# Score chunks of two head pairs issued together, odd chunks into slot 1 of the hidden-layer ring, odd second-layer groups behind both hidden groups

## The chip, the cores and the metric

The kernel runs on one core of one Trainium2 chip. The metric is the device time of one execution in microseconds, as the median of several runs. The engines that matter here are TensorE (PE, matmuls; PEld is its weight load), VectorE (DVE), ScalarE (ACT), GpSimd (POOL) and SyncE (SP, which issues DMAs). Each engine takes its instructions in the order in which they are written; semaphores tie the engines together.

## The reference, cut to what matters

```python
x  = L0_attn_x                       # (16, 512, 128)
xn = layernorm(x)
out = x + attention(xn) + ffn(xn)

# attention: 16 heads of 8, 8 blocks of 64 tokens. Block 0 of the queries sees all keys,
# block i >= 1 sees the keys of blocks i-1, i, i+1 (the last block: i-1, i)
att = einsum(q, k) / sqrt(8); p = softmax(att); out = einsum(p, v) @ Wo + bo

# ffn: 8 heads of 16, 16 experts, 2 chosen for each token and head
w = softmax(t @ expert_emb); topw, topi = top_k(w, 2)
hmid = gelu(einsum('td,edi->tei', t, W1) + b1)       # every expert, 64 wide
eo   = einsum('tei,eio->teo', hmid, W2) + b2
comb = (take(eo, topi) * topw).sum(axis=1); out = comb @ Wo + bo
```

## The kernel before, in words

All semaphores, buffers and orders are written out by hand. The program works through 16 batch entries of 512 tokens. Each entry has two phases: a **gelu phase**, in which the hidden layer of all experts of the FFN is made and, beside it, what attention needs first; and a **softmax phase**, in which the attention scores are made and go through the exponential on ACT. Gelu and softmax phases of successive entries are laid over one another: during the gelu phase of entry b+1 the rest of entry b's attention is finished and the projections of entry b+2 are made.

The gelu phase has 32 groups, `gi` = 0 to 31, in 16 pairs, `i` = 0 to 15 (`PAIRS`). For a group, `hidden(gi)` (line 916) issues 8 matmuls of 32 columns by 512 tokens into the PSUM buffer `ring`, slot `gi % 2` (two slots of two banks), and ACT applies gelu from that slot (line 553) into the SBUF ring `hid` of 8 groups, part of `arena`. PE waits for ACT's semaphore `hid_ready` before it writes the slot again. `second(n)` (line 925) multiplies pair n's hidden values by W2 into one bank, `u_bank` for even n and `g_bank` for odd n; it is called `LAG` = 3 pairs late. DVE takes the result of `second(n)` out in `gate_half(n)` (lines 711 to 718) and so frees the bank.

`score_chunks(i)` (line 889) makes plain scores of one head pair (g = i // 2) in two parts, even i: 12 matmuls into both banks of the PSUM buffer `chunks`, odd i: 8 matmuls into the same buffer. DVE takes their row maxima, `take_max(i)` (line 680), by which the softmax phase is later shifted. There is one buffer, so the chunks of pair i+1 wait for DVE's `take_max(i)` (semaphore `s_free`). These matmuls use 64x64 tiles of the array, all others around them have all rows and 32 or 128 columns.

`beside(i)` (line 1060) puts one more small job into most pairs, through `u_bank` or `g_bank`: turning o back (pairs 1 and 3, line 991), values (4, line 885), another turn (5, line 1000), the output projection (6, lines 1009 and 1010), the turn of the normalised input (7, line 851), three projections (8, 9, 10, line 860), a turn of maxima (11, line 910) and the routing logits (13, line 867). Odd pairs use `g_bank`, even pairs `u_bank`, and each job claims its bank only when the bank's last user is out. Pairs 0, 1 and 2 also hold parts of `attend(1)` (line 976).

In every pair PE's order is: hidden(2i), score_chunks(i), beside(i), second(i-3), hidden(2i+1). DVE's is: take_max(i), the DVE work of the beside job, gate_half(i-3). `uses_of_gelu` lists the uses of each PSUM buffer in PE's order; all engines count semaphore values from that list (classes `Uses` and `Count`).

## Time and profile before

| | before |
|---|---|
| median of 3 runs | 1095.39 us (1089.16 to 1101.37) |
| the profiled execution | 1094.1 us, span of its instructions 1092.0 us |
| mean granted TensorE clock | 0.997 |
| PE busy | 1003.1 us (92%), 18624 matmuls |
| DVE busy | 870.5 us (80%) |
| ACT busy | 797.0 us (73%) |
| POOL busy | 439.7 us (40%) |

Busy shares are means over the two kinds of phases, which have different limits. In a row of the trace the first number is the start in us from the start of the span, the second the duration; then come engine, line, operation, written buffer <- read buffers, shapes and the count of merged instructions, and in brackets how long the engine had been idle and what ended that. A row of several instructions lasts until the end of the last of them, and that end lies a little behind the start of what follows, because the engines overlap their instructions; distances between two starts are therefore the better measure of what work costs.

### The profile page before, as it was taken

How to read it: one execution, taken by the hardware profiler on the slowest of the kernel's cores; microseconds unless marked ns; L12 is line 12 of the kernel's file. 1: busy time of each engine (PE TensorE's matmuls, PEld its weight loads, DVE VectorE, ACT ScalarE, POOL GpSimd, SP SyncE). 2: the span in 40 equal slices, each digit the busy share in tenths (PEclk: the TensorE clock that was granted, in tenths of full speed). 3: DMA queues.
4: the chain of work that ended last, by engine and by line, in shares of the span. 5: the costliest groups of instructions: out<-in, count | busy, mean ns of one | idle time of the engine just before them, and what ended most of it. 6: DMA issues, size and time to landing. Idle time of an engine off the chain costs nothing.

```text
span 1092.0 us, 42038 instructions
## 1 busy us (share of the span) xinstructions
PE 1003.1 (92%) x18624; PEld 488.5 (45%) x18624; DVE 870.5 (80%) x1536; ACT 797.0 (73%) x882; POOL 439.7 (40%) x411
## 2 busy tenths in 40 slices
PE   1499999999999999999999999999999999999897
PEld 0134445454454544445444454544445354444534
DVE  8788888787978877887877888878797887888681
ACT  0378687786868768686786968768686886868684
POOL 4544172633517153261723517153261715426121
PEclk9999999999999999999999999999999999999999
DMA  1664827456483645738456482745738465572820
GB/s 59 133 127 92 177 45 169 92 121 141 84 167 60 152 101 113 159 59 169 80 116 135 87 167 56 162 95 116 152 68 170 71 142 107 109 159 49 172 51 21
DMA packets 114174, 123.01 MB, mean 113 GB/s; under 512 B 19053, under 2 KB 80877, under 8 KB 113886
## 3 DMA queue, kind: packets, MB, share of 16 engines
q1 hardware_dynamic: 113994, 120.33, 54.2%
q8 instruction: 147, 2.41, 0.9%
q14 instruction: 33, 0.27, 0.1%
HBM read 10.24 MB, written 4.19 MB: 13 GB/s over the span
## 4 chain that ended last, share of the span: by engine, by line
PE 62%; DVE 19%; ACT 12%; issue 3%; POOL 1%; SPq 1%; DMA 1%; ACTq 0%; POOLq 0%; DVEq 0%
PE ring L921 14%; ACT arena L538 9%; PE u_bank L934 7%; DVE part_max L685 6%; PE chunks L901 6%; PE g_bank L934 6%; PE u_bank L976 5%; DVE gated L717 4%; PE ring L960 4%; PE g_bank L976 4%; PE u_bank L860 3%; DVE v_dg L675 2%; PE chunks L946 2%; PE g_bank L867 2%; PE u_bank L1009 2%
## 5 line engine op out<-in xcount | busy, mean ns | idle before, releaser
L553 ACT ACTIVATE arena<-ring 128x1024 f32<-128x1024 f32 x512 | 498.3, 1022 | 244.5 <-PE ring L921 244.5
L459 POOL TENSOR_TENSOR gated<-gated 128x512 f32<-128x512 f32 x128 | 175.0, 1367 | 431.1 <-DVE gated L717 428.8
L685 DVE TENSOR_REDUCE part_max<-chunks 128x16 f32<-128x1024 f32 (+1 forms) x256 | 278.7, 1089 | 74.6 <-PE chunks L901 71.5
L921 PE MATMUL ring<-t_st,w_st 99*32 99x512 bf16 x4096 | 277.7, 383 | 0.0
L538 ACT ACTIVATE arena<-ring 128x1024 f32<-128x1024 f32 (+1 forms) x256 | 217.6, 929 | 6.0 <-PE ring L960 2.2
L921 PEld LDWEIGHTS ring<-t_st,w_st 99*32 99x32 bf16 x4096 | 113.2, 96 | 188.4 <-issue 97.5
L934 PE MATMUL g_bank<-arena,weights 128*32 128x512 f32 (+1 forms) x1152 | 139.1, 555 | 0.0
L934 PE MATMUL u_bank<-arena,weights 128*32 128x512 f32 x1024 | 137.1, 603 | 0.0
L960 PE MATMUL ring<-q_st,k_st 64*64 64x64 bf16 (+2 forms) x4096 | 107.1, 217 | 19.7 <-ACT arena L538 16.2
L717 DVE SCALAR_TENSOR_TENSOR gated<-g_bank,first,gated 128x512 f32<-128x512 f32 x128 | 95.8, 749 | 29.9 <-PE g_bank L934 28.8
L717 DVE SCALAR_TENSOR_TENSOR gated<-u_bank,first,gated 128x512 f32<-128x512 f32 x128 | 95.9, 749 | 26.4 <-PE u_bank L934 24.4
L960 PEld LDWEIGHTS ring<-q_st,k_st 64*64 64x64 bf16 x4096 | 69.7, 107 | 105.3 <-ACT arena L538 72.5
L901 PE MATMUL chunks<-k_st,q_st 64*64 64x192 bf16 (+1 forms) x2560 | 100.2, 249 | 15.0 <-issue 5.9
L901 PEld LDWEIGHTS chunks<-k_st,q_st 64*64 64x64 bf16 x2560 | 48.2, 106 | 125.2 <-issue 97.6
L468 POOL TENSOR_TENSOR y<-y,bo 128x128 f32<-128x128 f32 x64 | 27.2, 458 | 151.3 <-DMA y<-in_x 151.3
L976 PE MATMUL u_bank<-arena,v_dg 128*32 128x64 f32 (+3 forms) x1664 | 66.0, 287 | 0.0
L976 PE MATMUL g_bank<-arena,v_dg 128*32 128x64 f32 (+3 forms) x1664 | 57.9, 282 | 0.1
L666 DVE COPY gates<-chunks 128x512 f32<-128x512 f32 x32 | 20.7, 687 | 35.5 <-PE chunks L876 35.5
L976 PEld LDWEIGHTS g_bank<-arena,v_dg 128*32 128x32 f32 x1664 | 37.4, 110 | 14.3 <-issue 2.5
L946 PE MATMUL chunks<-gated,weights 128*32 128x256 f32 x512 | 41.3, 395 | 0.0
L934 PEld LDWEIGHTS g_bank<-arena,weights 128*32 128x32 f32 x1152 | 25.7, 108 | 29.1 <-issue 18.0
L934 PEld LDWEIGHTS u_bank<-arena,weights 128*32 128x32 f32 x1024 | 24.3, 108 | 31.1 <-issue 26.4
(112 smaller groups left out, 1159.3 us busy)
## 6 DMA issues: line engine op xcount, KB each, us to landing
gated<-gates SPq DMA_DIRECT2D x256, 256.0 KB, 5.5
t_st<-t_parts SPq DMA_DIRECT2D x96, 128.0 KB, 4.5
q_st<-q_parts SPq DMA_DIRECT2D x96, 128.0 KB
k_st<-k_parts SPq DMA_DIRECT2D x96, 128.0 KB, 2.9
xt<-in_x SPq DMA_DIRECT2D x16, 256.0 KB, 5.0
y<-in_x SPq DMA_DIRECT2D x16, 256.0 KB, 3.8
out<-y SPq DMA_DIRECT2D x16, 256.0 KB, 5.5
q_st<-m_parts SPq DMA_DIRECT2D x192, 4.0 KB, 1.7
```

The costliest lines, as they stand in the source:

```text
L459: nc.gpsimd.tensor_tensor(gated[:, 2 * j, :], gated[:, 2 * j, :], gated[:, 2 * j + 1, :], ALU.add).then_inc(halves_added, 1)
L538: nc.scalar.activation(prob_half[g // 4][:, g % 4, at:at + UNIT_WIDTH[n]], src, ACT.Exp).then_inc(prob_ready, 1)
L553: nc.scalar.activation(hid[:, gi % G_RING, :, :], ring[:, gi % 2, :, :], ACT.Gelu).then_inc(hid_ready, 1)
L685: nc.vector.tensor_reduce(part_max[:, g % 4, to:to + 2 * n].rearrange("p (a n) -> p a n", a=2), src, AX.X, ALU.max).then_inc(s_free, 1)
L717: nc.vector.scalar_tensor_tensor(gated[:, n, :], banks[at][:, :], b2col[:, n % 2:n % 2 + 1], gated[:, n, :], ALU.add, ALU.mult).then_inc(f ...
L860: ins = mm(banks[at][cols, :], weight[:, cols], xnT[:, :], start=True, stop=True)
L901: ins = mm((s_bank, c_bank)[crossed][HALF * half:HALF * (half + 1), col:col + width], q_st[p][rows, g, qb * BZ:(qb + 1) * BZ], k_st[p][row ...
L921: ins = mm(ring[32 * q:32 * (q + 1), gi % 2, a, :], w1_st[:, t * P + 32 * q:t * P + 32 * (q + 1)], t_st[p][:, h, :], start=True, stop=True)
L934: ins = mm(banks[at][32 * a:32 * (a + 1), tok], w2_sb[:, t, :], hid[:, slot, a % 2, tok], start=True, stop=True)
L946: ins = mm(c_bank[32 * q:32 * (q + 1), tok], head_sum[:, group, :], gated[:, 8 * group + 2 * q, tok], start=(group == 0 and tok.start == 0 ...
L960: ins = mm(ring[HALF * half:HALF * (half + 1), n, bank, c0:c0 + width], k_st[p][rows, g, m * BZ:(m + 1) * BZ], q_st[p][rows, g, lo:lo + wi ...
L976: ins = mm(banks[at][32 * q:32 * (q + 1), lo:lo + width], v_dg[:, V_ORDER.index(m), 4 * grp + q, :], prob_half[grp][:, q, col + off:col + ...
```

## The change

Score chunks are issued only in even pairs, for both pairs at once: first those of pair i+1, which now go into slot 1 of `ring` (banks of the hidden layer), then those of pair i into `chunks` as before. The odd chunks have semaphores of their own, `r_full` and `r_free`. Before them PE waits until gelu of the last group in slot 1 is done, and the hidden group 2i+1 of an even pair waits until DVE's `take_max(i+1)` has read slot 1. In odd pairs `second(i-3)` moves from between the two hidden groups to behind both. DVE takes both maxima at the start of an even pair, and `join_max` comes in pairs 6 and 14 in place of 7 and 15. No arithmetic is added or left out.

The core of the diff; `Uses` also gets a fifth place, R, and `full` and `free` a fifth entry.

```diff
-    return {"ch": (S, S), "sec": (U, G)}[kind][n % 2]
+    return {"ch": (S, R), "sec": (U, G)}[kind][n % 2]
...
     for i in range(PAIRS):
-        order.append(("ch", i))
+        if i % 2 == 0:
+            order += [("ch", i + 1), ("ch", i)]
...
             def take_max(i):
                 g = i // 2
-                dve.wait_ge(s_full, uses.full(("ch", i)))
+                dve.wait_ge((s_full, r_full)[i % 2], uses.full(("ch", i)))
                 n, to = ((8, 0), (6, 16))[i % 2]
-                src = chunks[:, :, 0:n * BZ].rearrange("p a (n w) -> p a n w", w=BZ)
+                src = (chunks, ring[:, 1, :, :])[i % 2][:, :, 0:n * BZ].rearrange("p a (n w) -> p a n w", w=BZ)
                 nc.vector.tensor_reduce(
                     part_max[:, g % 4, to:to + 2 * n].rearrange("p (a n) -> p a n", a=2), src, AX.X,
-                    ALU.max).then_inc(s_free, 1)
+                    ALU.max).then_inc((s_free, r_free)[i % 2], 1)
...
                 for i in range(PAIRS):
-                    take_max(i)
-                    if i % 8 == 7:
+                    if i % 2 == 0:
+                        take_max(i + 1)
+                        take_max(i)
+                    if i % 8 == 6:
                         join_max(i // 8)
...
-                            ins = mm((s_bank, c_bank)[crossed][HALF * half:HALF * (half + 1), col:col + width],
+                            bank = (ring[:, 1, crossed, :] if i % 2 else chunks[:, crossed, :])
+                            ins = mm(bank[HALF * half:HALF * (half + 1), col:col + width],
...
-                    score_chunks(i, p)
+                    if i % 2 == 0:
+                        if i > 0:
+                            pe.wait_ge(hid_ready, hid_s.at(2 * i))
+                        elif with_out:
+                            pe.wait_ge(prob_ready, prob_s.now)
+                        score_chunks(i + 1, p)
+                        score_chunks(i, p)
                     beside(i, with_out, early)
                     if with_out and i > 0 and i in ATTEND_AT:
                         attend(1, ATTEND_AT[i])
-                    if i >= LAG:
+                    if i >= LAG and i % 2 == 0:
                         second(i - LAG)
-                    if i > 0:
+                    if i % 2 == 0:
+                        pe.wait_ge(r_free, uses.full(("ch", i + 1)))
+                    else:
                         pe.wait_ge(hid_ready, hid_s.at(2 * i))
-                    elif with_out:
-                        pe.wait_ge(prob_ready, prob_s.now)
                     hidden(2 * i + 1, p)
+                    if i >= LAG and i % 2 == 1:
+                        second(i - LAG)
```

How the order moves, in the instructions of pairs 12 and 13, which hold few other jobs. Rows name line, operation, written buffer <- read buffers, shape, and the semaphores waited for; `w_st` and `weights` are W1 and W2. First TensorE in the kernel before, from hidden(24) to the first chunk of pair 13:

```order
L921 MATMUL ring<-t_st,w_st 32x512 [waits hid_ready]
L921 MATMUL ring<-t_st,w_st 32x512 x7
L901 MATMUL chunks<-k_st,q_st 64x192 [waits s_free]
L901 MATMUL chunks<-k_st,q_st 64x192 x7
L901 MATMUL chunks<-k_st,q_st 64x128 x4
L934 MATMUL g_bank<-arena,weights 32x512 [waits hid_ready,g_free]
L934 MATMUL g_bank<-arena,weights 32x512 x3
L921 MATMUL ring<-t_st,w_st 32x512 [waits hid_ready]
L921 MATMUL ring<-t_st,w_st 32x512 x7
L921 MATMUL ring<-t_st,w_st 32x512 [waits hid_ready]
L921 MATMUL ring<-t_st,w_st 32x512 x7
L901 MATMUL chunks<-k_st,q_st 64x192 [waits s_free]
```

The same place on TensorE after the change (lines 907, 927 and 940 are 901, 921 and 934 of before):

```order
L927 MATMUL ring<-t_st,w_st 32x512 [waits hid_ready]
L927 MATMUL ring<-t_st,w_st 32x512 x7
L907 MATMUL ring<-k_st,q_st 64x192 [waits r_free,hid_ready]
L907 MATMUL ring<-k_st,q_st 64x192 x7
L907 MATMUL chunks<-k_st,q_st 64x192 [waits s_free]
L907 MATMUL chunks<-k_st,q_st 64x192 x7
L907 MATMUL chunks<-k_st,q_st 64x128 x4
L940 MATMUL g_bank<-arena,weights 32x512 [waits hid_ready,g_free]
L940 MATMUL g_bank<-arena,weights 32x512 x3
L927 MATMUL ring<-t_st,w_st 32x512 [waits r_free]
L927 MATMUL ring<-t_st,w_st 32x512 x7
L927 MATMUL ring<-t_st,w_st 32x512 [waits hid_ready]
```

Between hidden(24) and hidden(25) stood the 12 chunk matmuls of pair 12 and second(9); now the 8 of pair 13 stand ahead of them, and wait for `hid_ready`, and hidden(25) waits for `r_free` in place of `hid_ready`.

TensorE in pair 13 of the kernel before, from its chunks to hidden(27):

```order
L901 MATMUL chunks<-k_st,q_st 64x192 [waits s_free]
L901 MATMUL chunks<-k_st,q_st 64x192 x7
L867 MATMUL g_bank<-first,t 128x128 [waits g_free,u_free]
L867 MATMUL g_bank<-first,t 128x128 x3
L934 MATMUL u_bank<-arena,weights 32x512 [waits hid_ready,u_free]
L934 MATMUL u_bank<-arena,weights 32x512 x3
L921 MATMUL ring<-t_st,w_st 32x512 [waits hid_ready]
L921 MATMUL ring<-t_st,w_st 32x512 x7
```

After the change, from hidden(26) to the start of hidden(28):

```order
L927 MATMUL ring<-t_st,w_st 32x512 [waits hid_ready]
L927 MATMUL ring<-t_st,w_st 32x512 x7
L872 MATMUL g_bank<-first,t 128x128 [waits g_free,u_free]
L872 MATMUL g_bank<-first,t 128x128 x3
L927 MATMUL ring<-t_st,w_st 32x512 [waits hid_ready]
L927 MATMUL ring<-t_st,w_st 32x512 x7
L940 MATMUL u_bank<-arena,weights 32x512 [waits hid_ready,u_free]
L940 MATMUL u_bank<-arena,weights 32x512 x3
L927 MATMUL ring<-t_st,w_st 32x512 [waits hid_ready]
```

The chunks are gone from this pair, the logits (line 867, now 872) stand right behind hidden(26), and second(10) stands behind hidden(27).

DVE in pairs 12 and 13 before the change: take_max(12), gate_half(9), take_max(13), the two instructions of the logits and gate_half(10):

```order
L685 TENSOR_REDUCE part_max<-chunks 128x16 [waits s_full]
L717 SCALAR_TENSOR_TENSOR gated<-g_bank,first,gated 128x512 [waits g_full]
L685 TENSOR_REDUCE part_max<-chunks 128x12 [waits s_full]
L632 TENSOR_REDUCE top<-g_bank 128x32 [waits g_full]
L633 TENSOR_TENSOR z<-g_bank,top 128x512 [waits dve_done]
L717 SCALAR_TENSOR_TENSOR gated<-u_bank,first,gated 128x512 [waits u_full,gates_in5]
```

And after it:

```order
L687 TENSOR_REDUCE part_max<-ring 128x12 [waits r_full]
L687 TENSOR_REDUCE part_max<-chunks 128x16 [waits s_full]
L720 SCALAR_TENSOR_TENSOR gated<-g_bank,first,gated 128x512 [waits g_full]
L634 TENSOR_REDUCE top<-g_bank 128x32 [waits g_full]
L635 TENSOR_TENSOR z<-g_bank,top 128x512 [waits dve_done]
L720 SCALAR_TENSOR_TENSOR gated<-u_bank,first,gated 128x512 [waits u_full,gates_in5]
```

Both maxima are now taken ahead of gate_half(9), which frees `g_bank` for the logits.

## Rows read from the trace of the kernel before

**Rows 1.** The page's group list: the gelu on ACT.

```profile
L553 ACT ACTIVATE arena<-ring 128x1024 f32<-128x1024 f32 x512 | 498.3, 1022 | 244.5 <-PE ring L921 244.5
```

**Rows 2.** Timeline of ACT, one gelu phase: start, duration, line, operation, buffers, count.

```profile
326.17 0.60 ACT L514 ACTIVATE xnT<-g_bank 128x512 f32<-128x512 f32 x1
...
340.99 1.94 ACT L553 ACTIVATE arena<-ring 128x1024 f32<-128x1024 f32 x2 [0.25 <-PE ring L921]
...
346.66 1.94 ACT L553 ACTIVATE arena<-ring 128x1024 f32<-128x1024 f32 x2 [0.27 <-PE ring L921]
348.82 1.02 ACT L553 ACTIVATE arena<-ring 128x1024 f32<-128x1024 f32 x1 [0.22 <-PE ring L921]
```

**Rows 3.** Timeline of PE, the same phase: its start and its last pairs.

```profile
302.32 0.61 PE L921 MATMUL ring<-t_st,w_st 99*32 99x512 bf16 x8
302.76 1.59 PE L976 MATMUL g_bank<-arena,v_dg 128*32 128x128 f32 x40
304.28 0.41 PE L901 MATMUL chunks<-k_st,q_st 64*64 64x192 bf16 x12
...
306.03 0.36 PE L901 MATMUL chunks<-k_st,q_st 64*64 64x192 bf16 x8 [0.35 <-DVE part_max L685]
...
344.77 0.41 PE L901 MATMUL chunks<-k_st,q_st 64*64 64x192 bf16 x12
345.12 1.06 PE L934 MATMUL g_bank<-arena,weights 128*32 128x512 f32 x8
346.00 1.06 PE L921 MATMUL ring<-t_st,w_st 99*32 99x512 bf16 x16
346.99 0.36 PE L901 MATMUL chunks<-k_st,q_st 64*64 64x192 bf16 x8
347.28 1.06 PE L934 MATMUL u_bank<-arena,weights 128*32 128x512 f32 x8
```

**Rows 4.** Timeline of DVE, the same phase.

```profile
304.75 1.23 DVE L685 TENSOR_REDUCE part_max<-chunks 128x16 f32<-128x1024 f32 x1 [0.87 <-PE chunks L901]
...
315.60 1.53 DVE L675 TENSOR_TENSOR v_dg<-u_bank,rows 64x320 f32<-64x320 f32 x4
...
345.24 1.23 DVE L685 TENSOR_REDUCE part_max<-chunks 128x16 f32<-128x1024 f32 x1
346.38 0.74 DVE L717 SCALAR_TENSOR_TENSOR gated<-g_bank,first,gated 128x512 f32<-128x512 f32 x1
347.40 0.96 DVE L685 TENSOR_REDUCE part_max<-chunks 128x12 f32<-128x768 f32 x1 [0.28 <-PE chunks L901]
```

**Rows 5.** Timeline of PE, the same phase: jobs beside the groups.

```profile
309.13 0.97 PE L976 MATMUL g_bank<-arena,v_dg 128*32 128x64 f32 x32
...
311.29 0.66 PE L991 MATMUL g_bank<-first,o_sb 128*128 128x128 f32 x4
...
314.40 1.15 PE L885 MATMUL u_bank<-weights,xnT 128*64 128x64 f32 x32 [0.25 <-DVE gated L717]
...
318.06 0.63 PE L1000 MATMUL g_bank<-first,o_tok 128*128 128x128 f32 x4 [0.36 <-DVE gated L717]
...
320.82 0.49 PE L1009 MATMUL u_bank<-weights,combT 128*128 128x128 f32 x2
...
322.80 1.06 PE L934 MATMUL g_bank<-arena,weights 128*32 128x512 f32 x8
...
330.75 1.07 PE L860 MATMUL g_bank<-xnT,weights 128*32 128x512 f32 x8
...
341.85 1.13 PE L867 MATMUL g_bank<-first,t 128*128 128x128 f32 x8
```

**Rows 6.** Busy time by stretch: us, PE, PEld, DVE, ACT, POOL busy, PEclk, DMA.

```profile
550.00:555.00 5.00, 3.60 (x112) 1.96 (x108) 4.83 (x8) 4.34 (x6) 1.47 (x1) 1.00 0.21 52
555.00:559.00 4.00, 3.77 (x76) 1.64 (x76) 3.83 (x6) 2.72 (x4) 0.19 (x1) 0.57 0.63 169
```

More of the change, by code:

```diff
@@ L85 @@
 MAX0, LOGITS = 11, 13
-S, C, U, G = range(4)
+S, C, U, G, R = range(5)
 PLACE = {"o0": U, "o1": G, "values": U, "back": G, "out": U, "xn": G, "t": U, "q": G, "k": U, "max0": G,
@@ L145, in __init__ @@
     def __init__(self):
-        self.count, self.order = [Count() for _ in range(4)], [[] for _ in range(4)]
+        self.count, self.order = [Count() for _ in range(5)], [[] for _ in range(5)]
     def phase(self, order):
-        for k in range(4):
+        for k in range(5):
             self.count[k].up(len(self.order[k]))
@@ L277, in program @@
         c_full, c_free = sem("c_full"), sem("c_free")
+        r_full, r_free = sem("r_full"), sem("r_free")
         banks = (s_bank, c_bank, u_bank, g_bank)
-        full, free = (s_full, c_full, u_full, g_full), (s_free, c_free, u_free, g_free)
+        full, free = (s_full, c_full, u_full, g_full, r_full), (s_free, c_free, u_free, g_free, r_free)
         hid_ready, prob_ready = sem("hid_ready"), sem("prob_ready")
@@ L681, in take_max @@
                 g = i // 2
-                dve.wait_ge(s_full, uses.full(("ch", i)))
+                dve.wait_ge((s_full, r_full)[i % 2], uses.full(("ch", i)))
                 n, to = ((8, 0), (6, 16))[i % 2]
-                src = chunks[:, :, 0:n * BZ].rearrange("p a (n w) -> p a n w", w=BZ)
+                src = (chunks, ring[:, 1, :, :])[i % 2][:, :, 0:n * BZ].rearrange("p a (n w) -> p a n w", w=BZ)
                 nc.vector.tensor_reduce(
                     part_max[:, g % 4, to:to + 2 * n].rearrange("p (a n) -> p a n", a=2), src, AX.X,
-                    ALU.max).then_inc(s_free, 1)
+                    ALU.max).then_inc((s_free, r_free)[i % 2], 1)
             def join_max(h):
-                dve.wait_ge(s_free, uses.full(("ch", 8 * h + 7)))
+                dve.wait_ge(r_free, uses.full(("ch", 8 * h + 7)))
+                dve.wait_ge(s_free, uses.full(("ch", 8 * h + 6)))
                 out = [mx[h][x][:, :].rearrange("p (g i) -> p g i", g=4) for x in range(2)]
@@ L900, in score_chunks @@
                             half = ab ^ crossed
-                            ins = mm((s_bank, c_bank)[crossed][HALF * half:HALF * (half + 1), col:col + width],
+                            bank = (ring[:, 1, crossed, :] if i % 2 else chunks[:, crossed, :])
+                            ins = mm(bank[HALF * half:HALF * (half + 1), col:col + width],
                                      q_st[p][rows, g, qb * BZ:(qb + 1) * BZ], k_st[p][rows, g, lo:lo + width],
                                      start=True, stop=True)
-                ins.then_inc(s_full, 1)
+                ins.then_inc((s_full, r_full)[i % 2], 1)
             def turn_max(h):
```

## The prediction

> **What bounds the kernel now.** I read the page first, then the list of waits, then the timeline of one gelu phase, engine by engine. The page shows PE busy for 92% of the span, while ACT stands idle for 244.5 us ahead of its gelus, all of it ended by PE's hidden groups [rows 1]. So in the gelu phases ACT waits for PE, and PE hardly waits for anyone.
>
> The timeline shows what one pair without another job costs PE [rows 3]. The 16 hidden matmuls (the second group of one pair and the first of the next) run from 346.00 to 346.99, the 8 chunk matmuls until 347.28, and `second` takes 0.88 (345.12 to 346.00). That makes 0.99 + 0.29 + 0.88 = 2.16 us; with 12 chunk matmuls (344.77 to 345.12, 0.35) it is 2.22 us. Two such pairs cost 4.38 us. ACT needs less: two gelus in a row take 1.94 us and a single one 1.02 [rows 2], so each starts 0.92 after the last, 3.68 us for four. The whole phase runs from hidden(0) at 302.32 [rows 3] to the start of gelu(31) at 348.82 [rows 2], **46.50 us**. There are 16 such phases, the first and the last with fewer jobs.
>
> **What is saved.** A chunk visit has a fixed part. One hidden group takes 0.44 (302.32 to 302.76), 16 matmuls 0.99 when chunks follow: 0.11 more than twice 0.44. Inside the visit, 8 matmuls (384 columns in each quarter of the array) take 0.29 and 12 (512 columns) take 0.35, so 128 columns cost 0.06, 384 cost 0.18, and 0.11 is left over [rows 3]. Together 0.22 us per visit. Half of the 256 visits go: 128 x 0.22 = 28 us of PE work at most. A merged visit takes 0.11 + 0.18 + 0.24 = 0.53 us.
>
> The Trainium skill, "TensorEngine Tiling (Array Packing)", Key Properties, says that changing the tiling mode drains TensorE. The 0.22 us agree with it, and by that rule alone the change would be a gain (second rival).
>
> **What is added: a loop through all three engines.** Before, both hidden groups of a pair waited only for gelu. Now hidden(2i+1) of an even pair stands behind this chain, in which each link waits for the one before: gelu of the last odd-slot group ends; the odd chunks go into that slot; DVE takes their maxima; hidden(2i+1) is written; its gelu runs; then the gelus of the next two groups, the second of which is again in slot 1. I call the start of the odd chunks X.
>
> - chunks to DVE: 0.41 (346.99 [rows 3] to 347.40 [rows 4]); the maximum 0.96 [rows 4]; DVE to PE 0.05 (the maximum at 304.75 ends at 305.98 [rows 4], the chunks start at 306.03 [rows 3]). By DVE, hidden(2i+1) can start at X + 1.42.
> - PE's own queue up to there: merged chunks 0.53, a job E, second 0.88: X + 1.41 + E. The later of the two counts.
> - hidden to its gelu: 0.66 (346.00 [rows 3] to 346.66 [rows 2]).
> - from that gelu to the third: 2 x 0.92, its end 1.02, and ACT to PE 0.05 (the trace of gelus has no such wait; I take DVE's value; it can't be under 0).
>
> From gelu(4k+1) to gelu(4k+5) that is 1.42 + 0.66 + 1.84 + 1.02 + 0.05 = **4.99 us** without a job, or 4.98 + E with one. PE has only 4 x 0.44 + 0.11 + 0.53 + 2 x 0.88 = 4.16 us of work in it and stands for some 0.8. The 0.22 saved thus vanish in a wait, and two light pairs cost 4.99 in place of 4.38. The same stretch measured before was 340.99 to 346.66, 5.67 us, with the logits in it [rows 2].
>
> **What is added: jobs of odd pairs come late.** They write `g_bank`, whose last user is `second` of the even pair, and DVE frees it in `gate_half`, now behind two maxima instead of one. From X: 0.41, then 0.87 (the maximum of 0.96, less the 0.09 by which that of 1.23 overlaps its follower), then 1.14 (345.24 to 346.38), other DVE work W, gate 0.75 and 0.05 [rows 4]: the bank is free at X + 3.22 + W. The job E' follows, then the odd pair's second hidden group. Its gelu is due 1.84 after that of hidden(2i+1). It is late by W + E' + 1.38 - max(1.42, 1.41 + E), if that is positive.
>
> Jobs, from starts or less 0.07 of overlap [rows 5]: turns of o 0.59, values 1.08, next turn 0.56, output projection 1.98 (320.82 to 322.80), each projection 0.89 (1.07 less the 0.18 by which the like row of `second` in [rows 3] overlaps), logits 1.06, the `attend` part of pair 1 0.90.
>
> | stretch from gelu | base and E | late |
> |---|---|---|
> | start to 1 | 0.44 + 1.52 of `attend` (302.76 to 304.28 [rows 3]) + 1.42 + 0.66 = 4.04 | |
> | 1 to 5 | 4.99 | pair 1: 0.59 + 0.90, hidden groups back to back else: 0.44 + 0.44 + 1.49 - 1.84 = 0.53 |
> | 5 to 9 | 4.98 + 1.08 | pair 3 waits for DVE's copy of o (0.68): 0.48 |
> | 9 to 13 | 4.98 + 1.98 | pair 5, W = 1.53 [rows 4]: 1.53 + 0.56 + 1.38 - 2.49 = 0.98 |
> | 13 to 17 | 4.98 + 0.89 | pair 7: ACT takes xn (0.60 [rows 2]) between its gelus: 0.55 |
> | 17 to 21 | 4.98 + 0.89 | pair 9, W = 0.7 for t: 0.7 + 0.89 + 1.38 - 2.30 = 0.67 |
> | 21 to 25 | 4.99 | none |
> | 25 to 29 | 4.99 | pair 13: 1.06 + 1.38 - 1.42 = 1.02 |
> | 29 to 31 | 1.84 | |
>
> The 0.68 for the copy of o and 0.7 for t are estimates from the gate's 0.74 [rows 4], as both read one 128 x 512 bank. The column sums: 4.04 + 4.99 x 3 + 4.98 x 4 + 4.84 + 1.84 = 45.61, late 4.23, and in the four stretches where PE comes late into the chunks the 0.11 ahead of them counts too: 0.44. Together **50.28 us against 46.50: +3.78 per phase**. Without the late jobs it would be 46.05 us, under that of before: the late jobs decide the sign.
>
> The first and last phase lack jobs, so their terms differ, but light pairs lose 0.61 each two; I take 3.8 for them too. The softmax phase stays: PE reaches it 0.88 later behind second(12), but ACT first loads a table after gelu(31), which covers that. `join_max(1)` comes earlier, and gains nothing there for the same reason. The wait for `s_free` ahead of the even chunks is for a maximum taken four groups earlier, and costs nothing. DMAs only get more time.
>
> Sum: 16 x 3.8 = 61 us on the profiled execution's 1094.1 us, which stands 1.3 us under the median. **1155 us.**
>
> **The rivals.** *The clock falls too (slower still).* PE now stands 0.8 us in every second pair. The trace has one place where PE was busy 3.60 of 5.00 us at full clock, and in the 4.00 us behind it the granted clock was 0.57 of 2.4 GHz, a mix with 1.2 GHz; that lost 0.43 x 4.00 = 1.7 us of full-speed work [rows 6]. Once per phase, 27 us: 1182 us. Against it: here PE lacks some 0.8 us in 5, there it was 1.4.
> The Trainium skill, "TensorE: Matmul & The Clock Gate", the part on a second failure mode with cycling PSUM queues, says that frequent short idle times can make the clock swing. What it would do is this rival.
>
> *The visits decide (faster).* If PE's queue stayed the bound everywhere, with DVE and gelu hidden, only the 28 us would count: 1066 us. This needs a loop of at most the 4.16 us that PE has to do, against 4.99; the 0.83 us would have to come out of links that are all read from rows. Jobs of even pairs don't help, as E lengthens both sides alike; only over 0.83 us of jobs in the odd pair fills PE's wait, and those are the ones that come late.
>
> *Late jobs don't show (no change).* If the odd jobs found `g_bank` free in time, the phase would be 50.28 - 4.23 = 46.05, that is 0.45 less than before, times 16: 1087 us. For it: their lateness is a difference of several terms. Against: W and both maxima stand in DVE's order ahead of the gate, as the order of instructions shows.
>
> **How the numbers follow.** The forecast 0.72, clock 0.13, late jobs not showing 0.08, visits 0.05, and 0.02 for a longer one yet. About 1% is what a measurement of this kernel can tell from no change. Half of the late jobs gone would give 1155 - 34 = 1121, which I take as the low end; the clock rival gives the high end, 1182, and a little for its size: 1188. Outside that lie the two rivals at 1087 and 1066 and the tail. Slower by over 1%: 0.87; within 1%: 0.08; faster: 0.05.
>
> **What would show it.** In the changed profile: gelu(4k+1) to gelu(4k+5) about 5.0 us in the lightest stretch (21 to 25), with ACT idle ended by PE some 1.2 us ahead of the second gelu of each even pair; PE waits on its hidden groups released by DVE's maxima, and on the odd chunks by ACT, where neither stood before; the logits waiting for `gate_half`; fixed cost of 128 visits gone from PE's busy time. It would be wrong if hidden(2i+1) started right behind `second` with no wait ahead of the chunks, if the clock row showed less than 1.00 in the phases, or if a light stretch took 4.4 us or less.

## The result and the profile after

| | before | after |
|---|---|---|
| median | 1094.7 us (6 runs, 1089.16 to 1101.37) | 1180.3 us (6 runs, 1176.84 to 1190.15) |
| ratio, 95% interval | | 1.0798 (1.0746 to 1.0851) |
| the profiled execution | 1094.1 us, span 1092.0 us | 1186.9 us, span 1184.8 us |
| mean granted clock | 0.997 | 0.977 |
| PE busy | 1003.1 us (92%) | 1004.4 us (85%) |

The change costs 85.6 us. Slower was forecast, with 1155 us and a range of 1120 to 1188; the size was 25 us too small.

The two mean clocks can't be set side by side. In both kernels the first gelu phase starts at half clock: 16 hidden matmuls take 1.90 us there, against 1.05 later. TensorE there, first before, then after:

```profile
49.08 1.90 PE L921 MATMUL ring<-t_st,w_st 99*32 99x512 bf16 x16
```

```profile
50.81 1.90 PE L927 MATMUL ring<-t_st,w_st 99*32 99x512 bf16 x16 [0.64 <-DVE part_max L687]
```

The record of the clock holds this in the trace after (27.3 us from 35.1 on, some 0.012 of the mean), but in the trace before it begins only at 57.2. What is compared below is therefore the number of stretches at 1.2 GHz between the first phase and the last: one before, five after.

The page after, its total for PE and the groups that answer to [rows 1] and to the maxima:

```profile
PE 1004.4 (85%) x18624; PEld 493.9 (42%) x18624; DVE 867.2 (73%) x1536; ACT 802.9 (68%) x882; POOL 438.3 (37%) x411
...
L555 ACT ACTIVATE arena<-ring 128x1024 f32<-128x1024 f32 x512 | 503.7, 1024 | 317.9 <-PE ring L927 316.3
...
L687 DVE TENSOR_REDUCE part_max<-ring 128x12 f32<-128x768 f32 x128 | 121.9, 952 | 66.0 <-PE ring L907 66.0
```

ACT stands idle ahead of its gelus for 317.9 us, 73 us more than in [rows 1]. The timeline of a whole gelu phase gives the reason. Its end, pairs 12 to 15 (start, duration, engine, line, operation), TensorE first:

```profile
369.21 0.36 PE L907 MATMUL ring<-k_st,q_st 64*64 64x192 bf16 x8
369.40 0.39 PE L907 MATMUL chunks<-k_st,q_st 64*64 64x192 bf16 x12
369.73 1.06 PE L940 MATMUL g_bank<-arena,weights 128*32 128x512 f32 x8
370.90 1.05 PE L927 MATMUL ring<-t_st,w_st 99*32 99x512 bf16 x16
372.78 1.13 PE L872 MATMUL g_bank<-first,t 128*128 128x128 f32 x8 [0.83 <-DVE gated L720]
373.84 0.61 PE L927 MATMUL ring<-t_st,w_st 99*32 99x512 bf16 x8
374.29 1.03 PE L940 MATMUL u_bank<-arena,weights 128*32 128x512 f32 x8
375.15 0.60 PE L927 MATMUL ring<-t_st,w_st 99*32 99x512 bf16 x8
375.68 0.36 PE L907 MATMUL ring<-k_st,q_st 64*64 64x192 bf16 x8
```

And DVE and ACT in the same pairs:

```profile
368.25 0.95 DVE L711 TENSOR_TENSOR m_parts<-m_tmp,m_parts 32x128 bf16<-32x128 f32 x1
369.23 0.75 DVE L720 SCALAR_TENSOR_TENSOR gated<-u_bank,first,gated 128x512 f32<-128x512 f32 x1
369.90 0.95 DVE L687 TENSOR_REDUCE part_max<-ring 128x12 f32<-128x768 f32 x1
370.76 1.22 DVE L687 TENSOR_REDUCE part_max<-chunks 128x16 f32<-128x1024 f32 x1
371.57 1.94 ACT L555 ACTIVATE arena<-ring 128x1024 f32<-128x1024 f32 x2 [1.21 <-PE ring L927]
371.89 0.74 DVE L720 SCALAR_TENSOR_TENSOR gated<-g_bank,first,gated 128x512 f32<-128x512 f32 x1
374.51 1.03 ACT L555 ACTIVATE arena<-ring 128x1024 f32<-128x1024 f32 x1 [1.00 <-PE ring L927]
```

The loop is all there. The odd chunks start at 369.21, their maximum is done at 370.85, hidden(25) starts at 370.90, its gelu at 371.57, 1.21 us after ACT ran dry. Then the late job: the logits stand 0.83 us for `gate_half`, which DVE starts at 371.89 behind two maxima, and gelu(27) starts at 374.51, 2.94 after gelu(25) instead of 1.84.

Start distances of the gelus in this phase and its neighbours, read from ACT's timeline, agree from phase to phase to 0.02 us in nearly all, except in the first two stretches. The last row is that of two light pairs, 17 to 21, in the last phase. The values that most phases show (for the first two stretches the smallest), beside the forecast (with the 0.11 for a late arrival at the chunks, where it was counted):

| from gelu | before | after, forecast | after, measured |
|---|---|---|---|
| 0 to 1 | 2.30 | 3.38 | 3.38 |
| 1 to 5 | 5.28 | 5.52 | 5.62 |
| 5 to 9 | 6.44 | 6.65 | 6.76 |
| 9 to 13 | 7.32 | 8.05 | 8.25 |
| 13 to 17 | 5.80 | 6.42 | 6.31 |
| 17 to 21 | 6.07 | 6.65 | 6.84 |
| 21 to 25 | 4.78 | 4.99 | 5.27 |
| 25 to 29 | 5.66 | 6.12 | 6.23 |
| 29 to 31 | 2.16 | 1.84 | 1.82 |
| two light pairs, last phase | 4.42 | 4.99 | 5.04 |

The sum of the first nine rows is 50.48 us after and 45.81 before: +4.67 in each of the 14 full phases, 65 us. In the first two stretches many phases take more than that. In the profiled execution after, gelu(0) to 5 took 9.00 us at best and 12.5 in the phase at 398 us. Busy time by stretch (us; PE, PEld, DVE, ACT, POOL busy; PEclk, DMA share, GB/s):

```profile
400.00:403.50 3.50, 1.23 (x32) 0.76 (x36) 1.67 (x2) 0.00 (x0) 0.58 (x2) 1.00 0.84 171
403.50:407.00 3.50, 3.50 (x48) 2.08 (x44) 2.49 (x13) 1.94 (x2) 2.14 (x4) 0.53 0.86 190
```

TensorE was busy 1.23 of 3.50 us at full clock (2.4 GHz), and the next 3.50 us ran at 0.53 of it, nearly all at 1.2 GHz. The same place on SyncE, TensorE and ACT:

```profile
399.53 0.59 SPq L347 DMA_DIRECT2D y<-in_x  x1
400.23 6.42 SPq L340 DMA_DIRECT2D gated<-gates  x5
401.39 0.17 PEld L907 LDWEIGHTS ring<-k_st,q_st 64*64 64x64 bf16 x8 [2.24 <-issue]
401.43 0.36 PE L907 MATMUL ring<-k_st,q_st 64*64 64x192 bf16 x8 [1.89 <-issue]
...
402.85 1.11 PE L927 MATMUL ring<-t_st,w_st 99*32 99x512 bf16 x16 [0.84 <-DVE part_max L687]
403.51 1.94 ACT L555 ACTIVATE arena<-ring 128x1024 f32<-128x1024 f32 x2 [4.32 <-PE ring L927]
```

The first chunks of a phase need the parts of q and k. SyncE had issued the last k part just ahead of y, at about 399.5, and the chunks started 1.9 us after. The profile calls that wait "issue"; the experiments below show that it is the DMA. The 0.84 us for the maximum follow at once; these are in every phase.

SyncE's queue ahead of the chunks, the same place, and below it the corresponding one in the kernel before:

```profile
382.29 4.53 SPq L329 DMA_DIRECT2D q_st<-m_parts  x6
386.86 1.46 SPq L312 DMA_DIRECT2D q_st<-in_zeros  x2
388.37 4.90 SPq L315 DMA_DIRECT2D q_st<-q_parts  x6
393.32 6.17 SPq L321 DMA_DIRECT2D k_st<-k_parts  x6
```

```profile
350.76 3.72 SPq L327 DMA_DIRECT2D q_st<-m_parts  x6
354.52 1.46 SPq L310 DMA_DIRECT2D q_st<-in_zeros  x2
356.02 3.85 SPq L313 DMA_DIRECT2D q_st<-q_parts  x6
359.92 5.40 SPq L319 DMA_DIRECT2D k_st<-k_parts  x6
```

Two things make the last k part late here. The queue starts 2.66 us after gelu(31) in place of 1.94, in every full phase. And it takes 17.2 us to issue in place of 14.6. This second time varies in both kernels, from 13.7 to 15.8 us before and from 13.8 to 17.2 after over the starts of phases 1 to 14, with the same mean of 15.2; the runs don't show why.

### The profile page after: what moved, and what is told of

Its sections match the earlier page's. It is cut to its first block, busy times and chain, and to the rows that moved or that the text cites. A ratio compares the mean times of both kernels' runs of the same rounds, so it can differ in the third digit from the quotient of the medians.

```text
span 1184.8 us, 42214 instructions
## 1 busy us (share of the span) xinstructions
PE 1004.4 (85%) x18624; PEld 493.9 (42%) x18624; DVE 867.2 (73%) x1536; ACT 802.9 (68%) x882; POOL 438.3 (37%) x411
## 4 chain that ended last, share of the span: by engine, by line
PE 50%; DVE 24%; ACT 17%; issue 6%; POOL 1%; DMA 1%; SPq 1%; DVEq 0%; ACTq 0%; POOLq 0%
DVE part_max L687 12%; PE ring L927 11%; ACT arena L540 8%; ACT arena L555 7%; PE u_bank L940 5%; DVE gated L720 5%; PE u_bank L982 5%; PE g_bank L940 4%; PE g_bank L982 4%; PE ring L966 4%; PE ring L907 3%; DVE v_dg L677 2%; PE chunks L952 2%; PE g_bank L872 2%; PE u_bank L1015 2%
## 5 line engine op out<-in xcount | busy, mean ns | idle before, releaser
L555 ACT ACTIVATE arena<-ring 128x1024 f32<-128x1024 f32 x512 | 503.7, 1024 | 317.9 <-PE ring L927 316.3
L927 PE MATMUL ring<-t_st,w_st 99*32 99x512 bf16 x4096 | 297.2, 389 | 29.8 <-ACT arena L555 14.5
L927 PEld LDWEIGHTS ring<-t_st,w_st 99*32 99x32 bf16 x4096 | 100.4, 97 | 230.9 <-issue 104.8
L687 DVE TENSOR_REDUCE part_max<-ring 128x12 f32<-128x768 f32 x128 | 121.9, 952 | 66.0 <-PE ring L907 66.0
L687 DVE TENSOR_REDUCE part_max<-chunks 128x16 f32<-128x1024 f32 x128 | 155.4, 1214 | 0.0
L966 PE MATMUL ring<-q_st,k_st 64*64 64x64 bf16 (+2 forms) x4096 | 104.2, 216 | 16.9 <-ACT arena L540 13.7
L907 PE MATMUL ring<-k_st,q_st 64*64 64x192 bf16 x1024 | 46.3, 256 | 31.8 <-ACT arena L555 15.9
L982 PE MATMUL g_bank<-arena,v_dg 128*32 128x64 f32 (+3 forms) x1664 | 61.2, 293 | 0.1
L907 PEld LDWEIGHTS ring<-k_st,q_st 64*64 64x64 bf16 x1024 | 19.0, 105 | 89.4 <-ACT arena L555 66.8
L907 PE MATMUL chunks<-k_st,q_st 64*64 64x192 bf16 (+1 forms) x1536 | 50.9, 236 | 0.0
L940 PEld LDWEIGHTS u_bank<-arena,weights 128*32 128x32 f32 x1024 | 32.7, 111 | 31.6 <-issue 10.1
```

The costliest lines, as they stand in the source:

```text
L555: nc.scalar.activation(hid[:, gi % G_RING, :, :], ring[:, gi % 2, :, :], ACT.Gelu).then_inc(hid_ready, 1)
L687: nc.vector.tensor_reduce(part_max[:, g % 4, to:to + 2 * n].rearrange("p (a n) -> p a n", a=2), src, AX.X, ALU.max).then_inc((s_free, r_fr ...
L907: ins = mm(bank[HALF * half:HALF * (half + 1), col:col + width], q_st[p][rows, g, qb * BZ:(qb + 1) * BZ], k_st[p][rows, g, lo:lo + width], ...
L927: ins = mm(ring[32 * q:32 * (q + 1), gi % 2, a, :], w1_st[:, t * P + 32 * q:t * P + 32 * (q + 1)], t_st[p][:, h, :], start=True, stop=True)
L940: ins = mm(banks[at][32 * a:32 * (a + 1), tok], w2_sb[:, t, :], hid[:, slot, a % 2, tok], start=True, stop=True)
L966: ins = mm(ring[HALF * half:HALF * (half + 1), n, bank, c0:c0 + width], k_st[p][rows, g, m * BZ:(m + 1) * BZ], q_st[p][rows, g, lo:lo + wi ...
```

## The experiments

**The odd seconds alone (`second_only`).** The kernel before with only the second part of the change.

```diff
-                    if i >= LAG:
+                    if i >= LAG and i % 2 == 0:
                         second(i - LAG)
...
                     hidden(2 * i + 1, p)
+                    if i >= LAG and i % 2 == 1:
+                        second(i - LAG)
```

> The kernel before with only the second part of the change: odd seconds behind both hidden groups. Theory: hidden(2i+1) of odd pairs now comes 1.28 us behind the last odd-slot group, whose gelu is done 1.73 us behind it, so TensorE waits 0.45 us in light pairs and nothing where the odd pair has a job; second(12) stands 0.88 us later and so do the DMAs behind the maxima of the softmax phase. 0.5 to 1 us per phase: 1100 to 1112. Rival (this move is the main loss of the change): 1130 or more.

Measured: 1117.8 us, ratio 1.0232 (1.0202 to 1.0261), a little above what was expected. Light stretches of the last phase take 4.80 us, where 4.38 + 0.45 = 4.83 was worked out, against 4.42 before. But stretches with jobs rise too (9 to 13 from 7.32 to 7.61, 17 to 21 from 6.07 to 6.40), so that a phase costs 46.39, 0.58 more, 8 us in all. Most of the rest is at the start of phases: gelu(0) to 1 is up to 4.32, and 1 to 5 up to 6.89 in the three phases in which the clock falls. So the second part alone, without the new loop, already brings the late DMAs and the falls.

**The first part alone (`second_back`).** The changed kernel with the odd seconds between the hidden groups again.

```diff
-                    if i >= LAG and i % 2 == 0:
+                    if i >= LAG:
                         second(i - LAG)
...
                     hidden(2 * i + 1, p)
-                    if i >= LAG and i % 2 == 1:
-                        second(i - LAG)
```

> The changed kernel without its second part: all odd seconds again between the two hidden groups. Theory: light stretches 5.0 (second ends 0.08 us before hidden(2i+1) of the odd pair is due), but where the odd pair has a late job, second stands behind it too and adds up to 0.88: 25 to 29 from 6.23 to about 7.1, 9 to 13 from 8.25 to about 9.1; the start of a phase gains as in last_back. About 1200 to 1230. Rival (the second part is a loss here as it was alone): below 1160.

Measured: 1223.3 us, 1.1167 (1.1131 to 1.1203). Light stretches 5.00, 25 to 29 at 6.98, 9 to 13 at 8.94. So the first part alone is the larger loss, and the second part, a loss of 25 us when alone, takes 43 us off it: it lets the second hidden group of the odd pair go ahead of the 0.88 us of `second`, whose result is not needed so soon.

**Merging without the ring (`merge_only`).** The kernel before with both visits in the even pair, the odd chunks written over the even ones, so that its maxima are in part wrong; the ring's slot stays free.

```diff
-                claim(("ch", i))
+                if i % 2 == 0:
+                    claim(("ch", i))
...
-                    score_chunks(i, p)
+                    if i % 2 == 0:
+                        score_chunks(i, p)
+                        score_chunks(i + 1, p)
...
-                dve.wait_ge(s_full, uses.full(("ch", i)))
+                dve.wait_ge(s_full, uses.full(("ch", i | 1)))
```

> The kernel before with both chunk visits in the even pair, the odd chunks written over the even ones in the same buffer, and both maxima waiting for both; the slot of the ring is left alone. Its maxima are those of the odd chunks in part, so its output isn't the reference's; the work is the same but for that. Theory (merging saves 0.22 us of TensorE per visit saved, and the loss of the change comes from the loop through the ring): light two pairs 4.16 to 4.2 us in place of 4.38, in all 20 to 28 us less than before, about 1070. Rival (merging itself is worth nothing or costs): 1095 or more.

Measured: 1094.1 us, 1.0008 (0.9992 to 1.0024). My expectation missed, and by the whole gain. Light stretches of two pairs take 4.59 us against 4.42 before. Its timeline of TensorE and ACT:

```profile
1049.85 0.58 PE L902 MATMUL chunks<-k_st,q_st 64*64 64x192 bf16 x20
1050.36 1.07 PE L935 MATMUL g_bank<-arena,weights 128*32 128x512 f32 x8
1051.25 1.05 PE L922 MATMUL ring<-t_st,w_st 99*32 99x512 bf16 x16
1051.90 3.77 ACT L553 ACTIVATE arena<-ring 128x1024 f32<-128x1024 f32 x4 [0.41 <-PE ring L922]
1052.11 1.04 PE L935 MATMUL u_bank<-arena,weights 128*32 128x512 f32 x8
1052.98 0.61 PE L922 MATMUL ring<-t_st,w_st 99*32 99x512 bf16 x8
1053.90 0.62 PE L922 MATMUL ring<-t_st,w_st 99*32 99x512 bf16 x8 [0.30 <-ACT arena L553]
1054.44 0.58 PE L902 MATMUL chunks<-k_st,q_st 64*64 64x192 bf16 x20
```

The merged visit is as cheap as forecast: 0.51 us (1049.85 to 1050.36) against 0.35 + 0.29, and TensorE is busy 17.0 us less in all (986.1 against 1003.1). But then four gelus follow one another on ACT without a gap, and TensorE has to wait until 1053.90 to write the slot of a hidden group. The ring holds two groups. From hidden(2i+1) of an even pair, its gelu starts 0.66 later, it and the next one take 1.94 and 0.05 to hand over, then come hidden 0.44, switch 0.11, chunks 0.51 and second 0.88: 4.59, as measured. All the other work of the even pair now stands between two hidden groups, and two slots can't carry ACT over it.

**Spreading the merged work (`merge_even`).** The same kernel, with the second of even pairs behind both hidden groups.

```diff
-                    if i >= LAG:
+                    if i >= LAG and i % 2 == 1:
                         second(i - LAG)
...
                     hidden(2 * i + 1, p)
+                    if i >= LAG and i % 2 == 0:
+                        second(i - LAG)
```

> The kernel of merge_only (before, with both chunk visits in the even pair, odd written over even; its output isn't the reference's) with the second of even pairs behind both hidden groups instead of between them. Theory (merging gained nothing there because ring holds two groups only, and the even pair had 1.51 us of other work between its hidden groups: hidden to gelu 0.66, two gelus 1.99, hidden 0.44, switch 0.11, chunks 0.51, second 0.88 make 4.59, as measured): spread over the gaps, light two pairs fall to 4.2 (TensorE's own work, 4.16), and the kernel to 10 to 25 us under before, about 1078. Rival (a merged visit saves nothing on TensorE): 4.4 or more, 1094 or more.

Measured: 1121.0 us, 1.0264 (1.0217 to 1.0311): the total missed. Light stretches do fall below those of before, to 4.33, and 5 to 9 falls from 6.44 to 5.57. But 17 to 21 rises from 6.07 to 6.73, 21 to 25 from 4.78 to 5.38, 25 to 29 from 5.66 to 6.13. So with even gaps merging takes 0.09 us off a light stretch; why the stretches with jobs lose more than that is open.

**VectorE's side of the loop (`max_short2`).** The changed kernel with the odd maximum over 64 instead of 384 columns of each bank (its target is cleared once at the start, and these maxima are not the full ones).

```diff
-                n, to = ((8, 0), (6, 16))[i % 2]
+                n, to = ((8, 0), (1, 16))[i % 2]
```

> The changed kernel with the odd maximum over the first 64 of 384 columns in each bank (and its target cleared once at the start), so that it takes about 0.25 us instead of 0.96; its output isn't the reference's. Theory (the loop has two sides of like length, VectorE's 1.42 and TensorE's own queue 1.41 plus jobs): light stretches of the last phase fall only from 5.04 to about 4.98, the first stretch from 3.38 to 2.7, and late jobs come 0.7 earlier: 25 to 29 from 6.23 to 5.5, 9 to 13 from 8.25 to 7.5. 2 to 3 us per phase, about 1140. Rival (VectorE's maximum alone holds the loop): light stretches fall to about 4.4, in all below 1110.

Measured: 1130.8 us, 1.0333 (1.0296 to 1.0371). Light stretches 4.97, the first one 2.72, 25 to 29 at 5.80, 9 to 13 at 7.61. The light stretch and the first came as expected, 25 to 29 fell less (5.5 was expected) and the total more (1140). It settles the form of the loop: the maximum takes 0.29 us in place of 0.95, and a light stretch only 0.07 us less, as is to be expected when TensorE's own queue up to the hidden group is as long. What it does help are the late jobs and the first stretch, where no second stands in the way.

**Freeing the bank earlier (`gate_first`).** The changed kernel with `gate_half` ahead of the even maximum.

```diff
                     if i % 2 == 0:
                         take_max(i + 1)
+                        if i >= LAG:
+                            gate_half(i - LAG)
                         take_max(i)
...
-                    if i >= LAG:
+                    if i >= LAG and i % 2 == 1:
                         gate_half(i - LAG)
```

> The changed kernel with one exchange on VectorE: in even pairs gate_half stands behind the odd maximum and ahead of the even one. Theory (jobs of odd pairs are late because g_bank is freed behind two maxima): gelu(25) to 29, with the logits, from 6.23 to about 5.5; 9 to 13 from 8.25 to about 7.3; 17 to 21 from 6.84 to about 6.3; light stretches of the last phase stay 5.04. Some 2.3 us per phase, in all about 1145. Rival (the lateness isn't the bank's): stretches unchanged, 1180.

Measured: 1188.7 us, 1.0896 (1.0836 to 1.0956): no gain, where 1145 us was expected. The logits' stretch, 25 to 29, falls to 5.36, even more than expected, so their lateness was that of `g_bank`. But 9 to 13 rises to 8.56 and 13 to 17 from 6.31 to 7.37. Its timeline in pair 5:

```profile
1130.51 1.22 DVE L687 TENSOR_REDUCE part_max<-chunks 128x16 f32<-128x1024 f32 x1
...
1131.64 1.52 DVE L677 TENSOR_TENSOR v_dg<-u_bank,rows 64x320 f32<-64x320 f32 x4
...
1133.21 1.06 PE L942 MATMUL u_bank<-arena,weights 128*32 128x512 f32 x8 [1.27 <-DVE v_dg L677]
```

DVE now waits for the second of the even pair before it takes the even maximum, then takes out the values, and TensorE's next second stands 1.27 us for `u_bank`. In the changed kernel that second follows without a wait; there it is the job of pair 5 ahead of it that stands, for `g_bank`:

```profile
1122.74 0.63 PE L1006 MATMUL g_bank<-first,o_tok 128*128 128x128 f32 x4 [1.29 <-DVE gated L720]
```

The order on DVE that served one of the two result banks here made the other late by as much.

**What is late at the start of a phase.** SyncE issues, in this order, the maxima of the running entry, two DMAs of zeros, six of q and six of k for the next. The odd seconds now put second(12) ahead of the turn of the maxima, from which the first of these DMAs gets its data. First that one call is put back, in the changed kernel (`last_back`):

```diff
-                    if i >= LAG and i % 2 == 0:
+                    if i >= LAG and (i % 2 == 0 or i == PAIRS - 1):
                         second(i - LAG)
```

> The changed kernel with one call put back: second(12) of pair 15 stands between the two hidden groups again; all other odd seconds stay behind both. Theory (second(12) behind hidden(31) delays the turn of the maxima and with it the whole queue of SyncE by some 0.9 us, so that the k parts come late for the next phase): the stretches gelu(0) to 1 and 1 to 5 come back to near 3.38 and 5.62 in most phases, fewer clock falls, 8 to 15 us less than the changed kernel, about 1168. Rival (the k parts are late for another reason, the longer issue times of SyncE itself): no change, 1180.

Measured: 1168.9 us, 1.0688 (1.0634 to 1.0742), 11 us less than the change. 0 to 1 is 3.38 in seven of the 14 full phases and longer in the others by 0.1 to 1.8; in the changed kernel it is 3.38 in only one of them. 1 to 5 is above 5.63 in one phase instead of five, and the later stretches are those of the change. SyncE's queue now starts 1.68 us after gelu(31) instead of 2.66, but takes 13.4 to 16.6 us to issue. The four longest of these, 16.0 to 16.6 us, stand ahead of the four latest starts (4.31 to 5.22). So the rival of that expectation, the issue times of SyncE itself, has a part in it too.

Then the zeros and parts of q ahead of the maxima, in the changed kernel (`sp_after`) and in the one before (`sp_before`):

```diff
-                place_max(1, p)
                 if more:
                     restack_q(1 - p)
+                place_max(1, p)
+                if more:
                     restack_k(1 - p)
```

> The changed kernel, with SyncE issuing the zeros and parts of the next q ahead of the maxima of the running entry instead of behind them, so that the k parts are issued some 6 us earlier. Theory (k parts land too late at the start of a phase, TensorE stands 1.7 to 2.2 us there, and the clock then falls): gelu(0) to gelu(1) 3.38 us in every phase 1 to 14, gelu(1) to gelu(5) 5.62 everywhere, no clock below 1.00 there, all other stretches unchanged, so phases of 50.5 us; 16 to 22 us less than the changed kernel, about 1163. Rival (the loop's short waits bring the clock down): the falls stay, about 1180.

> The kernel before, with the same exchange on SyncE. Theory: gelu(0) to gelu(1) becomes 2.30 us in all phases 1 to 14 (it was up to 3.70) and the one wait on the maxima may move; 3 to 6 us less than before, about 1090. Rival (the maxima now land too late for the fifth head pair of the softmax phase): waits there, no gain or a loss of up to 16 x 1 us, 1095 to 1110.

Measured: 1184.8 us (1.0848, 1.0787 to 1.0909) and 1129.0 us (1.0328, 1.0305 to 1.0352). Both totals missed: 1163 and 1090 were expected. At the start of a phase the expectations hold. 0 to 1 is 3.38 and 2.30 (once 2.31) in every phase 1 to 14, and no stretch 1 to 5 is above 5.62 and 5.28: with only SyncE's order changed, the waits there are gone, which shows that they had been for the DMAs. But the cost goes to the softmax phase, where the maxima are now late. Waits of TensorE for the maxima (us in total, times, longest), first the changed kernel with q ahead, then the kernel before with q ahead:

```profile
PE ring L967 <- DMA q_st<-m_parts: 25.2, 15, 2.4
```

```profile
PE ring L961 <- DMA q_st<-m_parts: 36.3, 15, 3.9
```

For the kernel before the rival of my expectation came true, and more strongly than it said. The clock falls there too, 11 times between the first phase and the last, in a kernel that has none of the new loop, and each time beside a wait for the maxima of 1.98 to 3.92 us.

So only the zeros were moved ahead, out of `restack_q`, which take 1.46 us of SyncE's time; alone in the kernel before (`zeros_before`), and with second(12) put back in the changed one (`zeros_last`):

```diff
+                if more:
+                    zeros_q(1 - p)
                 place_max(1, p)
                 if more:
                     restack_q(1 - p)
```

> The kernel before, with only the two DMAs of zeros into the next q issued ahead of the maxima on SyncE (they take 1.46 us of its queue, and it stands idle there for 3.9 us), the q and k parts behind the maxima as before. Theory: the k parts are issued 1.4 us earlier, gelu(0) to 1 is 2.30 in nearly all phases (it was 2.67 to 3.70 in five), and the maxima aren't late; 3 to 6 us less than before, about 1088. Rival: no difference, 1092.

> The changed kernel with second(12) put back between the hidden groups of pair 15 and with the zeros ahead of the maxima. Theory: all of phases 1 to 14 at 50.5 us, gelu(0) to 1 at 3.38, no clock fall behind the start of the first phase; what is left against the kernel before is the loop and the late jobs, 14 x 4.7 us and a little for the first and last phase: about 1163, ratio 1.063. Rival (the falls come from the loop's own short waits): as last_back, 1169 or more.

Measured: **1088.3 us, 0.9937 (0.9912 to 0.9961)**, 0.6% faster than the kernel before, and 1163.5 us, 1.0625 (1.0596 to 1.0654). In the second the clock falls nowhere between the first phase and the last, and in phases 1 to 14 the sums are 50.5 us, but for one of 51.1 and one of 50.3. Its loop and its late jobs are those of the change, unaltered.

## Why the prediction was right, and where it wasn't

**The 85.6 us, split by runs.** With the start of the phases mended in both, 1163.5 - 1088.3 = 75.2 us are left for the loop and the late jobs. The other 10.4 us are the late k parts and the clock falls behind them: mending them gains 16.8 us after (1180.3 to 1163.5) and 6.4 before (1094.7 to 1088.3). That 1180.3 still lies within the range is in part luck: its high end was set for the clock rival, and the late DMAs, which the prediction did not count, took up that room. The loop and the late jobs alone would give 1094.7 + 75.2 = 1170 us.

**The loop was right in mechanism and size.** It was given 4.99 us for light pairs; 5.04 was measured, 5.00 in `second_back`. The short maximum bears out that its two sides are equally long. The first stretch came out exactly.

**The late jobs were right in mechanism.** The logits wait on `gate_half` 0.83 us as worked out, and `gate_first` removed that. Their stretches were forecast 0.1 to 0.2 us too short in five of seven cases and 0.1 too long in one (13 to 17). The seventh was mis-sized for a cause I had left out: 21 to 25 was given no lateness and took 5.27. DVE's work on the turned maxima of pair 11 now stands ahead of gate_half(8), and that ahead of the odd maximum, which starts 0.69 us after its chunks (369.21 to 369.90) in place of 0.41.

**The sum over phases was mis-sized.** "+3.78 per phase" measured +4.67. "I take 3.8 for them too" was worse: with the phases' starts mended, the last one takes 46.59 us against 41.28, +5.3, and the first 53.37 against 45.54, +7.8. Two light pairs lose 0.62 us in the last one, and the first phase starts at half clock, which in the changed kernel lasts longer: the hidden groups run at the full rate from 57.6 on in `zeros_before`, and in `zeros_last` the group at 60.86 still takes 1.07 us instead of 0.61. How much of the 7.8 us is the clock's, no run separates.

**The step that failed outright** is "DMAs only get more time", with "PE reaches it 0.88 later behind second(12) ... which covers that". ACT is covered: from gelu(31) to the next gelu(0) it is 18.54 us in most phases, against 18.50 before. SyncE is not. The maxima's DMAs head a queue of 14 more that the next phase's first chunks wait for, and that queue had no slack: already before, gelu(0) to 1 was up to 3.70 instead of 2.30. Now the queue starts 0.72 us later, and over phases 1 to 14 this stretch is too long by 14.0 us in sum instead of 4.3, with 7.8 us of slower work at the lower clock behind it. `last_back` measured this step alone at 11 us. It is not the whole of the error: the sum over the 14 full phases was 12.5 us too small, and that over the first and last 5.5.

**One sign did not come.** "Fixed cost of 128 visits gone from PE's busy time" would be 28 us. PE was busy 1004.4 us after and 1003.1 before; in `zeros_last`, without the falls, 996.0. In `merge_only`, which merges the same visits, it is 17.0 us less. Why the changed kernel shows some 10 us less of a saving than that, the runs don't tell.

**The clock rival** was worth its chance, but its place was wrong. A clock row under 1.00 in the phases was named as a sign of being wrong, and in five phases of the profiled execution it came. Each time it fell at the start of the phase, where TensorE had stood 1.04 to 2.06 us for the DMAs and then 0.84 for the maximum. The length of the wait alone does not decide: behind one of 1.71 us, at 119.69, it did not fall. The loop's own waits did not bring it down. In `zeros_last` they are all there, 0.70 us in each light stretch and once 1.29 us for `g_bank` in every phase but the first, and there is no fall between the first phase and the last. The Trainium skill, "TensorE: Matmul & The Clock Gate", the part on a second failure mode, would have the clock swing with frequent short idle times; in this kernel it doesn't.

**The rival that visits decide** asked whether waits would hide. `merge_only` goes further than I had gone: even without the loop through the ring, merging comes to a ratio of 1.0008. The fixed cost of a visit is real: 0.64 us of two visits became 0.51, besides the second 0.11 ahead of it. That agrees with the Trainium skill, "TensorEngine Tiling (Array Packing)", Key Properties, by which changing the tiling mode drains TensorE. Saving it gains no time here, where what is saved turns into a wait for a slot.

## What to carry to other kernels

When a buffer ring of two slots couples a producer to a consumer of nearly equal speed, as here, look at the longest work between two fills, and not only at the sum: merge visits only if the gaps stay even, and be wary of lending a slot of the ring to work that needs a round through a third engine. Before a call is moved past another, follow each queue that starts behind it, those of DMAs too, to the next place that waits for their last member. And when a wait is taken away on one of two shared banks, look at once at the other.

## What the runs showed of the hardware

- A wait that the profile calls "issue" can be a DMA's. Waits like that of 1.89 us at 401.43 are gone in all of phases 1 to 14 in `sp_after`, where only SyncE's order was changed.
- The clock behind a wait can cost nearly as much as the wait. The 1.89 us at 401.43 made gelu(0) to 1 1.96 us longer; gelu(1) to 5 right behind, with the clock at 0.53 in 403.5 to 407, was 1.57 us longer (7.19 instead of 5.62). Yet in `zeros_last` a wait of 1.29 us in every phase but the first, among several shorter ones, is nowhere followed by a fall.
- The time in which SyncE issues the same 20 DMAs is not fixed: 13.7 to 15.8 us before and 13.8 to 17.2 after, from one phase to the next of one execution.
- Most stretches between gelus repeat within 0.02 us from phase to phase, and between executions of kernels that differ only elsewhere. In such a kernel a table of starts from one trace shows a difference of 0.1 us per phase, 1.4 us in all, where single executions of the changed kernel spread from 1176.8 to 1190.2 us.
